# Layer 0 by row pairs in f32, for 27 chunks instead of 23, with x not shifted and new engine orders

### What is the reference?

```python
def _conv_ref(x, weight):            # the same for both layers, each with its own weight (16, 6, 11)
    causal_mask = jnp.tril(jnp.ones((2048, 2048), dtype=bool))
    xm = jnp.where(causal_mask, x, 0)
    y = jax.lax.conv_general_dilated(xm, weight[:, None, :, :], window_strides=(1, 1), padding=((5, 0), (5, 5)),
                                     dimension_numbers=('NCHW', 'OIHW', 'NCHW'), feature_group_count=16)
    return jnp.where(causal_mask, y, 0)

def _gn(v, G=8, eps=1e-5):           # mean and variance over 2 channels x 2048 x 2048
    g = v.reshape(1, G, 2, 2048, 2048)
    m = jnp.mean(g, axis=(2, 3, 4), keepdims=True)
    s = jnp.var(g, axis=(2, 3, 4), keepdims=True)
    return ((g - m) / jnp.sqrt(s + eps)).reshape(v.shape)

x = x + _conv_ref(_gn(x), L0_conv_weight)    # x: (1, 16, 2048, 2048) f32
x = x + _conv_ref(_gn(x), L1_conv_weight)
```

### What does the change do?

Layer 0's early chunks are computed by row pairs, as layer 1's are: x lies in the store with its even and its odd patch rows apart, GpSimd forms the differences, and three f32 products (the sum of both weights on the even rows, one weight on each difference) go to three banks of PSUM; ScalarE copies the first out and VectorE adds it to the other two. The early chunks are now those with q from 2 (channel 0) and from 3 (channel 1), 27 of them; the chunks left for the split f16 path are 5. x is no longer shifted by the sample mean or masked ahead of the convolution, and the fix-ups follow from the true mean. In layer 1, 27 chunks instead of 25 go by pairs. Twelve pieces of the upper triangle instead of five are summed by ScalarE instead of being counted by VectorE. The orders of all engines are new and given as strings.

```diff
-FE = (4, 5)
-FP = (3, 4)
-FE_MIN, FP_MIN = min(FE), min(FP)
-EARLY_LOADS = [(ch, q) for q in reversed(range(FE_MIN, NQ)) for ch in range(CPG) if q >= FE[ch]]
-COVER = [(1, 10)]
-EARLY = [cq for cq in EARLY_LOADS if cq not in COVER] + COVER
+F = (2, 3)
+F_MIN = min(F)
+EARLY = [(ch, q) for q in reversed(range(F_MIN, NQ)) for ch in range(CPG) if q >= F[ch]]
 NE = len(EARLY)
-LATE_LOADS = [(ch, 0) for ch in range(CPG)] + [(ch, q) for ch in range(CPG) for q in range(1, FE[ch])]
-LATE = list(LATE_LOADS)
+LATE = [(ch, 0) for ch in range(CPG)] + [(ch, q) for ch in range(CPG) for q in range(1, F[ch])]
 NP0 = len(LATE)
-STATS_BEFORE = 2
-STATS_INSIDE = 7
-MASKS_AT = 1
-WARM_START = 18
+WARM_START = 22
...
-UPS_SUMMED = (5, 7, 9, 11, 13)
+UPS_SUMMED = (0, 1, 2, 3, 4, 5, 6, 7, 8, 9, 10, 13)
...
+def half_of(q):
+    return nc_of(q) // 2
+def tiles_in(q):
+    return TPC if TPC * half_of(q) <= BANK else TPC // 2
+def parts_of(q):
+    return [(t, t + tiles_in(q)) for t in range(0, TPC, tiles_in(q))]
...
+LOADS = "xxxxxxxxxxxxyxuxxyxuxuxuxyuxuxuxyuxuxuxyxxuuuuuu"
+COUNTS = "xxxxxxoxoxoxxoxxooyoxoxxoyoxoxoxoxoyoxoxooxoyoxmoxooxoyoxoxououoshaob"
+ACT_READS = "ooooooooUoooUoUoUooUoUooUooUoUooUooooUooUoUo"
+POOL_READS = "ddddddddddddmdmmdmdmmmdmmdmmdmmmdmmdmdmdmdmdmdmdmd"
...
-STEPS0 = [(ch, -1) for ch in range(CPG)] + [(ch, q) for ch in range(CPG) for q in (*range(FP[ch]), *reversed(range(FP[ch], FE[ch])))]
-PLAIN0 = [k for k, (ch, q) in enumerate(STEPS0) if q < FP[ch]]
+LATE_STEPS = [(ch, q) for ch in range(CPG) for q in range(F[ch])]
+STEPS0 = [(ch, -1) for ch in range(CPG)] + LATE_STEPS
 NS0 = len(STEPS0)
-FORMS = list(EARLY)
-STEPS1 = ([(0, 0), (0, 1), (1, 0), (1, 1), (0, 2), (1, 2), (1, 3)]
-          + [(ch, q) for q in range(FP_MIN, NQ) for ch in range(CPG) if q >= FP[ch]])
-NP1 = sum(FP)
+STEPS1 = ([(0, 0), (0, 1), (1, 0), (1, 1), (1, 2)]
+          + [(ch, q) for q in range(F_MIN, NQ) for ch in range(CPG) if q >= F[ch]])
+NP1 = sum(F)
 SPLITS = STEPS1[NP1:]
 NS1 = len(STEPS1)
 assert sorted(STEPS1) == [(ch, q) for ch in range(CPG) for q in range(NQ)]
 AHEAD = 2
-SPLITS_IN = [2, 2, 1, 2, 2, 2, 2] + [1] * 2 + [2] * 5
-assert sum(SPLITS_IN) == len(SPLITS)
+SPLITS_IN = [2, 2, 2, 2, 1] + [1] * 18
...
+        def x_planes(ch, q):
+            return by_parts(chunk(ch, q), q, 1 + half_of(q))
+        def y_planes(ch, q):
+            return by_parts(raw_flat(ch, q), q, half_of(q))
...
+        def part_ps(n):
+            k, t0, t1 = EPARTS[n]
+            at, half = PSUM_AT["part", n] * BANK, half_of(EARLY[k][1])
+            return [psum[:, at + BANK * r:at + BANK * r + (t1 - t0) * half].rearrange("p (t k) -> p t k", k=half) for r in range(3)]
...
+            def differ(k):
+                ch, q = EARLY[k]
+                x, n = x_planes(ch, q), tiles_in(q)
+                pool.wait_ge(s_low[LOW_NO[ch, q]], 16)
+                if k >= 3:
+                    pool.wait_ge(s_emm, eparts_upto(k - 3))
+                e = diff_at(k).rearrange("p (n t k) -> p n t k", t=n, k=half_of(q))
+                link(G.tensor_tensor(e, x[:, :, 1, :, 0:half_of(q)], x[:, :, 0, :, 1:], ALU.subtract))
+                if q == F[ch]:
+                    G.tensor_copy(late_edge(ch)[:, PAD:].rearrange("p (k two) -> p two k", two=2), x[:, 0, :, 0, 1:]).then_inc(s_edge, 1)
+                    pool.wait_ge(s_edge, EDGES_UPTO[k])
+                pool.wait_ge(s_bn, BN_UPTO[LOW, (ch, q)])
+                G.tensor_tensor(x[:, :, 1, :, 1:], x[:, :, 1, :, 1:], x[:, :, 0, :, 1:], ALU.subtract).then_inc(s_diff0, 1)
+                if q > F[ch]:
+                    pool.wait_ge(s_diff0, k + 1)
+                    if q + 2 < NQ:
+                        pool.wait_ge(s_emm, eparts_upto(EARLY.index((ch, q + 1))))
+                    to = ring_edge(ch, q)
+                    G.tensor_copy(to[:, 0:3:2], x[:, 0, :, 0, 1:]).then_inc(s_edge, 1)
+                    G.tensor_copy(to[:, 1], diff_of(k)[:, 0]).then_inc(s_edge, 1)
+            def mask(k):
+                ch, q = EARLY[k]
+                y, n, w = y_planes(ch, q), tiles_in(q), min(IPC // 2 + 1, half_of(q))
+                m = mask_y.rearrange("p (n t) (w two) -> p n two t w", t=n, two=2)
+                pool.wait_ge(s_raw, eparts_upto(k))
+                if k == 0:
+                    pool.wait_ge(s_cst16, 16)
+                for p in range(TPC // n):
+                    strip = y[:, p, :, :, 0:w]
+                    G.tensor_tensor(strip, strip, m[:, p, :, :, 0:w], ALU.mult).then_inc(s_masked, 1)
...
+            def early_out(n):
+                k, t0, t1 = EPARTS[n]
                 ch, q = EARLY[k]
-                act.wait_ge(s_emm, k + 1)
-                act.wait_ge(s_bn, BN_UPTO[LOW, (ch, q)])
-                act.wait_ge(s_edge, EDGE_NO[ch, q] + 1)
-                A.activation(raw_of(ch, q), early_ps(k), ACT.Identity).then_inc(s_raw, 1)
+                act.wait_ge(s_emm, n + 1)
+                act.wait_ge(s_edge, EDGES_UPTO[k])
+                A.activation(y_part(ch, q, t0, t1)[:, 1], part_ps(n)[0].rearrange("p t k -> p (t k)"), ACT.Identity).then_inc(s_raw_a, 1)
...
+            def early_sum(n):
+                k, t0, t1 = EPARTS[n]
+                y = y_part(*EARLY[k], t0, t1)
+                dve.wait_ge(s_raw_a, n + 1)
+                V.tensor_tensor(y, part_both(n), y[:, 1:2].broadcast_to([P, 2, y.shape[-1]]), ALU.add).then_inc(s_raw, 1)
...
-                elif letter == "p" and k < HOOK:
-                    dve.wait_ge(s_raw, k + 1)
-                    raw = raw_of(*FORMS[k])
-                    V.tensor_scalar(raw, raw, SCALE0, NEG_SHIFT, ALU.mult, ALU.add).then_inc(s_scaled, 1)
+                elif letter == "r":
+                    early_sum(FIRST_PARTS + k)
                 elif letter == "f":
-                    ch, q = FORMS[k]
-                    dve.wait_ge(s_xs[k], 16)
-                    dve.wait_ge(s_formed, k + 1)
-                    V.scalar_tensor_tensor(raw_of(ch, q), raw_of(ch, q), 1.0, tiled(form_of(k)), ALU.mult, ALU.add,
+                    ch, q = EARLY[k]
+                    dve.wait_ge(s_low[k], 32)
+                    dve.wait_ge(s_formed, FORMED_UPTO[k])
+                    V.scalar_tensor_tensor(raw_of(ch, q), raw_of(ch, q), SCALE0, tiled(form_of(k)), ALU.mult, ALU.add,
...
-            def early_plan(k):
+            def part_plan(n):
+                k, t0, t1 = EPARTS[n]
                 ch, q = EARLY[k]
-                right = [edge(ch, q + 1).unsqueeze(1)] if q < NQ - 1 else None
-                moves = moves0(q, [x_of(ch, q)], right)
-                return [(b, t, cnt, bands[:, 0, ch, di, dj], src[0], PAD + p0 - di, width, o)
-                        for dj in range(2) for di in range(2) for b, t, cnt, src, p0, width, o in moves[dj]]
-            def early_ready(k):
+                half, x, e, size = half_of(q), x_planes(ch, q), diff_of(k), t1 - t0
+                p, out, plan = t0 // size, part_ps(n), []
+                for r, weights in ((0, lambda dj: wsum0[:, ch, dj]), (1, lambda dj: bands[:, 0, ch, 1, dj]), (2, lambda dj: bands[:, 0, ch, 0, dj])):
+                    own = e[:, t0:t1] if r == 1 else x[:, p, r // 2, :, 1:]
+                    plan.append((r, 0, size, weights(0), own[:, :, t0:], t0))
+                    if r == 1:
+                        plan.append((r, 0, min(size, TPC - 1 - t0), weights(1), e[:, t0 + 1:min(t1 + 1, TPC), t0:], t0))
+                    else:
+                        plan.append((r, 0, size - 1, weights(1), own[:, 1:, t0:], t0))
+                        if t1 < TPC:
+                            plan.append((r, size - 1, 1, weights(1), x[:, p + 1, r // 2, 0:1, 1 + t0:], t0))
+                    if t1 == TPC and q < NQ - 1:
+                        right = ring_edge(ch, q + 1)[:, r:r + 1]
+                        plan.append((r, size - 1, 1, weights(1), right, IPC // 2))
+                last_of = {m[0]: j for j, m in enumerate(plan)}
+                first_of = {m[0]: j for j, m in reversed(list(enumerate(plan)))}
+                return [partial(T.matmul, out[r][:, t:t + cnt, k0:], wt, src, start=first_of[r] == j, stop=last_of[r] == j)
+                        for j, (r, t, cnt, wt, src, k0) in enumerate(plan)]
```

More of the change, by code:

```diff
@@ L84 @@
 PLAIN_AT = [TPC * sum(nc_of(k) for k in range(q)) for q in range(NQ + 1)]
-XS_AT = {(ch, q): TPC * sum(nc_of(k) for k in range(FE[ch], q)) for ch in range(CPG) for q in range(FE[ch], NQ + 1)}
+XS_AT = {(ch, q): TPC * sum(nc_of(k) for k in range(F[ch], q)) for ch in range(CPG) for q in range(F[ch], NQ + 1)}
 XS_WORDS = max(XS_AT[ch, NQ] for ch in range(CPG))
[L87 to L91, removed]
@@ L92 @@
-EDGE_WORDS = _at
 T1_WORDS = PAD + NI
 BIG_WORDS = TPC * (PAD + NI)
+RING_AT, _at = {}, 0
+for _ch in range(CPG):
+    for _q in (F[_ch] + 1, F[_ch] + 2):
+        RING_AT[_ch, _q % 2] = _at
+        _at += 3 * half_of(_q)
+LATE_EDGE_AT = {}
+for _ch in range(CPG):
+    LATE_EDGE_AT[_ch] = _at
+    _at += PAD + nc_of(F[_ch])
+LAST_DIFF_AT = _at
```

(143 more changed lines are left out.)

471 lines of the change are left out of this document (227 added, 244 removed), and 3 rows, old and new, of the table E_HOMES.

### What does the profiler show before the change?

One profiled execution on the slowest core, in us unless ns is written; L12 is line 12 of the kernel. 1 busy time (PEld: TensorE's weight loads), 2 busy tenths in 40 slices (PEclk: granted clock), 3 DMA queues, 4 the chain that ended last, 5 costly groups with the idle time before them and its releaser, 6 DMA issues.

```text
span 382.9 us, 6194 instructions; the slowest of 8 cores (381.2 to 382.9 us)
## 1 busy us (share of the span) xinstructions
PE 371.4 (97%) x2281; PEld 237.4 (62%) x2281; DVE 271.3 (71%) x526; ACT 228.1 (60%) x283; POOL 84.0 (22%) x205
## 2 busy tenths in 40 slices
PE   8999999999999999999999999999998989999994
PEld 3857655877766765555555655555564657765694
DVE  1287778366398999989779838798988798723332
ACT  2454656787675758888479953668657364421222
POOL 1321211111200006415625002121000433211113
PEclk9999999999999999999999999999999999999999
DMA  7999999999993998369996100287682757899433
GB/s 157 316 318 330 329 318 322 339 335 334 327 334 89 236 239 159 93 143 217 232 245 203 73 2 0 112 212 208 211 205 92 198 165 215 235 224 253 178 139 112
DMA packets 16382, 80.85 MB, mean 211 GB/s; under 512 B 2016, under 2 KB 4832, under 8 KB 15584
## 3 DMA queue, kind: packets, MB, share of 16 engines
q1 hardware_dynamic: 16352, 80.46, 72.7%
HBM read 62.62 MB, written 34.59 MB: 254 GB/s over the span
## 4 chain that ended last, share of the span: by engine, by line
PE 51%; DVE 17%; DMA 15%; SPq 9%; ACT 4%; issue 3%; POOL 0%; POOLq 0%; DVEq 0%; ACTq 0%
PE psum L1233 29%; PE psum L1400 18%; DMA big<-xu 15%; DVE bn L943 6%; SPq L631 6%; PE psum L1444 3%; SPq L641 2%; DVE store L1098 2%; ACT junk L827 1%; DVE store L1198 1%; PE psum L1421 1%; DVE big L1191 1%; PE psum L1339 1%; ACT store L837 1%; DVE sc L956 1%
## 5 line engine op out<-in xcount | busy, mean ns | idle before, releaser
L1233 PE MATMUL psum<-store,bands 128*128 128x384 f32 (+25 forms) x416 | 123.2, 440 | 0.1
L1233 PE MATMUL psum<-store,wparts 128*128 128x400 f16 (+19 forms) x588 | 99.2, 326 | 0.5 <-DVE store L1119 0.5
L1233 PEld LDWEIGHTS psum<-store,bands 128*128 128x128 f32 x416 | 73.8, 189 | 32.4 <-issue 12.4
L1400 PE MATMUL psum<-store,wparts 128*128 128x448 f16 (+35 forms) x681 | 77.2, 261 | 4.8 <-DVE big L1191 3.8
L1233 PEld LDWEIGHTS psum<-store,wparts 128*128 128x128 f16 x588 | 56.2, 97 | 40.5 <-issue 0.7
L1400 PEld LDWEIGHTS psum<-store,wparts 128*128 128x128 f16 x681 | 48.8, 96 | 25.7 <-issue 6.4
L806 ACT ACTIVATE store<-store,sc 128x128 f32<-128x128 f32 (+15 forms) x32 | 37.7, 1197 | 24.8 <-DMA store<-xl 24.8
L943 DVE BATCH_NORM_STATS2 bn<-big 128x6 f32<-128x512 f32 (+1 forms) x43 | 26.4, 679 | 33.0 <-DMA big<-xu 33.0
L943 DVE BATCH_NORM_STATS2 bn<-store 128x6 f32<-128x512 f32 (+4 forms) x88 | 43.1, 563 | 6.3 <-POOL store L707 6.3
L894 ACT ACTIVATE big<-psum,sc 128x384 f32<-128x384 f32 (+10 forms) x26 | 21.4, 824 | 40.3 <-PE psum L1400 35.6
L1191 DVE SCALAR_TENSOR_TENSOR big<-psum,sc,big 128x768 f32<-128x768 f32 (+7 forms) x22 | 19.8, 906 | 22.4 <-ACT big L894 22.4
(11 more groups left out here) (209 smaller groups left out, 423.0 us busy)
## 6 DMA issues: line engine op xcount, KB each, us to landing
out_u<-xu SPq DMA_DIRECT2D x16, 1023.5 KB, 11.6
big<-xu SPq DMA_DIRECT2D x15, 1023.5 KB, 26.6
store<-xl SPq DMA_DIRECT2D x2, 1032.0 KB, 12.7
store<-xl SPq DMA_DIRECT2D x2, 968.0 KB, 23.6
store<-xl SPq DMA_DIRECT2D x2, 904.0 KB, 29.0
out_l<-big SPq DMA_DIRECT2D x2, 896.0 KB, 5.1
store<-xl SPq DMA_DIRECT2D x2, 840.0 KB, 27.2
store<-xl SPq DMA_DIRECT2D x2, 776.0 KB, 29.6
```

Of the source, the lines that this page charges most:

```text
L1233: ins = T.matmul(out[:, t:t + cnt, o:o + width], wt, src[:, :, p0:p0 + width], start=b not in seen, stop=last_of[b] == n)
L1400: ins = T.matmul(out[r][:, t:t + cnt, k0:], wt, src[:, :, k0:], start=r not in started, stop=last_of[r] == j)
```

### How fast was the old version?

| what | value |
|---|---|
| time, median of 3 runs | 384.47 us (384.39 to 384.49) |
| span of the profiled execution | 382.9 us (cores from 381.2 to 382.9 us) |
| TensorE matmul busy | 371.4 us (97%), 2281 records |
| VectorE / ScalarE / GpSimd busy | 271.3 (71%) / 228.1 (60%) / 84.0 (22%) us |
| granted TensorE clock | full in nearly all of the span |
| DMA | 80.85 MB, mean 211 GB/s; 301 to 330 GB/s from 10 to 120 us |

### What was expected?

TensorE, busy 97% of the span, was taken to bound the kernel: 384.5 + 14 - 34 - 4 + 3 + 1 gave some 364 us, put at 363 us for the new orders, with a range of 352 to 374.

### Did it help?

The kernel now needs 3.3% more time.

The changed kernel takes 397.48 us (396.98 to 397.98) against 384.48 us in the same comparison: a ratio of 1.0334, interval 1.0319 to 1.0349. The forecast was 363 us.

A forecast was written before the change was run, and what follows sets the result against it.

The forecast's parts named there:

- f32 phase: Early layer-0 products: three products for two rows, but four more chunks and more single-tile products, together about 14 us more.
- New engine orders: Layer 1: the new orders may close a little of the idle time, taking some 364 to 363 us.
- strongest counter-case: Early phase: GpSimd's differences or VectorE's emptying can't keep pace, 25 us or more longer, about 388 us; slower overall 0.05.
- products over one tile: Early f32 phase: these short products rise from 42 to 97, each with a weight load; estimated some 10 us.
- late phase: Split f16 products of layer 0: of 16,900 output columns 10,240 stay, about 34 us less.
- just fits, with perhaps 1 us of waiting: Mixing, statistics at 120 us to layer 1 near 206: VectorE has some 75 us of work in 85, 1 us waiting.
- Layer 1: Two chunks go from four products to three, 4 us less; 3 us taken back for VectorE's added splitting.

### Why was the prediction wrong?

The forecast was 363 us with 0.93 for faster; the kernel takes 397.5 us, 13 us more than before.

**The main cause is the place of four copies, and the forecast left it out.** The forecast said that TensorE bounds the kernel, added up TensorE's work and waits, and took their end for the end of the kernel. That step failed: what comes behind TensorE's last product grew from 4.2 to 18.4 us. The change also moves four of the sixteen copies of the upper triangle (about 1 MB each, HBM to HBM) from the layer-0 phase to between layer 1's stores, eight there before and twelve now. All stand in one DMA queue, so the last stores wait behind them: calculation ended at 379.6 us, the kernel at 395.9 us. With the four copies put into the stretch from 204 us, where the DMA engines were 0.18 busy, the changed kernel took 384.17 us; the kernel before with only the copies moved late took 400.67 us against 385.0. That is 13 us one way and 16 the other, 3 to 4 us a copy.

**The copies explain the loss, not the missing gain.** With the four copies moved the changed kernel only reached the time of the old one; the other 21 us of the 34.5 between forecast and result lie in the calculation. On the slowest cores the parts changed like this, with the forecast behind each: f32 phase +15.8 us (+14), late products -24.3 (-33), from there to layer 1's first product behind its statistics +2.6 (0), from that product to TensorE's last +4.7 (-1), behind TensorE's last +14.2 (0); together +13.0. New engine orders were to give 1 to 2 us more.

**The strongest counter-case that the forecast named did not happen.** It said that GpSimd's differences and VectorE's emptying might not keep pace with the f32 phase. TensorE was busy for all of 40 to 120 us there, and 29.9 of the 30 us ahead of it.

**The f32 phase: near.** Forecast 14 us longer, measured 15.8 (its end moved from 137.3 to 153.1 us). A chunk of 176 patch rows fell from 9.2 to 7.4 us, a fifth and not a quarter: the products over one tile come on top. The forecast put 10 us on them with no row behind it; here such a product comes every 0.14 to 0.20 us, so its 55 more make an estimated 8 to 11 us. The four added chunks took 36 us, the other 23 some 20 us less.

**The late phase: 34 us less, with 1 us of waiting, was forecast; 24 came.** The late products, the split f16 ones of layer 0, take 59.1 us from the end of the f32 phase instead of 83.4. TensorE's work did fall nearly as counted; the rest went to waits of 1.1 and 5.3 us, and to 2.6 us of products at the lower clock behind the second. Between them and layer 1's products behind its statistics TensorE waited twice more for VectorE, 1.4 and 1.5 us. The step that failed is that VectorE, with some 75 us of work in 85, "just fits, with perhaps 1 us of waiting". The work was right: from the statistics to layer 1's first product (124 to 213.5 us) VectorE was busy for 75.4 us. That it fits did not follow: I added up busy times and asked nothing of the x loads of the mixing, the step in which VectorE adds x to the scaled result of each chunk computed in f32. These have grown from 23 to 27 chunks, share the queue with copies, and are needed in a shorter stretch. With one row in 128 of each copy moved, so nearly no copies (377.7 us), VectorE waited 4.0 us for them and layer 1's products behind the statistics started at 223.1 us; in the changed kernel it was 7.8 and 225.4 us; with four of its copies moved into the idle stretch ahead of layer 1 11.9 and 229.4 us on the slowest core; with eight copies ahead of layer 1, as the kernel before has them, 21.5 us and 243.7 us. Loads are not all of it: with nearly no copies TensorE waited 1.6 us for VectorE in the late products, but still 3.4 us behind them. Taking nearly all of ScalarE's squares away, with the four copies moved, left the slowest core's start where it was (229.7 us) and the time some 2 us lower; so ScalarE isn't the main limit there.

**Layer 1: 1 us less was forecast, 4.7 us more came,** from the first product behind the statistics to TensorE's last (147.5 us before, 152.2 now). Some 4 us of this belong to the late copies as well: with four of them moved it took 148.1 us, and the stall of 2.7 us near 372 us, with the lower clock behind it (0.50 from 374 to 377.5 us), was gone. What is left is +0.6 where -1 was forecast, so the saved products were eaten up. Two more chunks by pairs do spare TensorE products, but VectorE must make their differences and both splits (31.8 us for one of its steps against 27.8), and only five chunks of four products, instead of seven, stand ahead to cover it. TensorE waited 5.0 us once at 277 us and ran at a lower clock behind that (0.91 from 280 to 290 us). With that step of VectorE made lighter (31.8 to 10.7 us), on top of the four moved copies, the kernel took 373.6 instead of 384.2 us, and layer 1 137.8 instead of 148.1. That sizes the limit; it is not a way to the same output.

What stays open: how much of the 10.6 us of that last run belongs to the waits and how much to the clock was not separated. The profile names no releaser for TensorE's stall near 372 us. It stands on all eight cores of the changed kernel (0.6 to 2.7 us) and on two of eight when the kernel before issues its copies late (1.7 and 1.4 us), and on no core of the runs with four copies moved, eight ahead of layer 1 or nearly none. So it goes with the late copies, but what TensorE waits for is not shown. Nor is it shown why the cores wait so differently for the same x loads.

### What carries over to other kernels?

When the engine that bounds a kernel gets faster, count the queue that it leaves behind: here stores and pure copies share one DMA queue, and four copies of 1 MB issued late cost 13 to 16 us. Put such copies where the DMA share is low and where no load that somebody waits for is issued behind them. The old kernel had eight ahead of layer 1 and took 384.5 us, with no wait of VectorE for the mixing loads in its profile; the new one took 397.9 us with them and waited 21.5 us for these loads. A phase shortened on one engine needs a sum for each of the others and for its loads, in the order of their instructions, not of busy times alone.

### What was not expected of the hardware?

- A copy of 1023.5 KB from HBM to HBM cost 3 to 4 us of the end of the kernel when it was issued late, between the last stores (15.7 us for four in the kernel before, 400.67 against 385.0 us; 13.3 us in the changed one).
- With the four copies in the idle stretch the wait for the x loads differed between the cores of one execution from 5.2 to 11.9 us, and the start of layer 1 with it from 223.0 to 229.4 us. The slowest core sets the time.
- Behind one wait of 5.3 us the granted clock had fallen (0.69 from 180 to 190 us), and twenty equal records behind it took 6.8 instead of 4.2 us: this wait cost more than its length.
- Behind an f32 product over a single tile of 24 columns the next one started after 0.14 us (22.69 to 22.83 us), though its two records lasted 0.30 us, and behind one of 104 columns after 0.20 us, with records lasting 0.36: they cost less than their busy times suggest.
